# The last block attention of a hybrid kernel: 32-row score matmuls, a gate added by TensorE, part of the weights on GpSimd, and projections in halves

## The diff under test

The keys are kept without the zeros: `k3` has 33 columns for each block, made on all 128 partitions at once, and each group's scores come from a matmul of 32 rows and 33 columns (32 of them for a unit instead of 8). Scores of a unit lie in four banks, one set for all units. The gate is transposed once, and TensorE adds gate times values in the same accumulation as weights times values, on a bank that a matmul with zeros clears first. Adding the node's share and scaling go to GpSimd for the first three units and stay on VectorE for the fourth. The q and k projections, the making of q and k, and the output projection work by halves of the columns. VectorE's order of work is written out by unit.

```diff
@@ -272,17 +272,20 @@
         msk = late[:, 3 * P:3 * P + BL * KN].rearrange("p (b k) -> p b k", k=KN)
         gate3 = late[:, 6 * P:8 * P].rearrange("p (b k) -> p b k", k=C)
         node_gate = sb("node_gate", [P, BL])
-        added = work[:, 0:BL * G * KN].rearrange("p (b g k) -> p b g k", g=G, k=KN)
-        k3 = work[:, 6 * NT:6 * NT + J * BL * G * KN].rearrange("p (s g k) -> p s g k", g=G, k=KN)
+        added = area(0, 1)[:, 0:BL * KN]
+        gate_tr = area(1, 1)[:, 0:BL * C]
+        mx3 = area(1, 1)[:, N:N + J * 32].rearrange("p (j s) -> p j s", j=J)
+        sm3 = area(1, 1)[:, 2 * N:2 * N + J * 32].rearrange("p (j s) -> p j s", j=J)
+        mean3 = area(1, 1)[:, 3 * N:3 * N + J * BL]
         q3 = area(2, 4).rearrange("p (s h q) -> p s h q", h=H3, q=C)
         v3 = [flat2(dA), flat2(dBu)]
         vm3 = [flat2(hst), flat2(hC)]
-        s3 = [work[:, (14 + 2 * k) * NT:(14 + 2 * k) * NT + G * BL * KN] for k in range(2)]
-        a3 = [area(18 + k, 1) for k in range(2)]
-        at3 = [area(20 + k, 1) for k in range(2)]
+        SC = G * BL * KN
+        k3 = work[:, 6 * NT:6 * NT + J * BL * KN].rearrange("p (s k) -> p s k", k=KN)
+        s3 = [work[:, 6 * NT + (j + 1) * SC:6 * NT + (j + 2) * SC] for j in range(J)]
+        a3 = [area(13 + j, 1) for j in range(J)]
+        at3 = [area(17 + k, 1) for k in range(2)]
         o3 = area(22, 1)
-        mx3 = sb("mx3", [P, 2, 32])
-        sm3 = sb("sm3", [P, 2, 32])
 
 
         NB, NOPS = a["L3_ffn_attn_mask"].shape
...
@@ -944,7 +950,20 @@
             pool.wait_ge(x_new, 2 * 3)
             link(nc.gpsimd.iota(code_base, pattern=[[-4 * NOPS, NB], [-4, NOPS]], base=4 * STEPS,
                                 channel_multiplier=0, allow_small_or_imprecise_dtypes=True))
-            nc.gpsimd.memset(k3, 0.0).then_inc(filled, 1)
+
+            def block_weights(j):
+
+                keys = s3[j].rearrange("p (s k) -> p s k", k=KN)
+                a_ = a3[j].rearrange("p (s k) -> p s k", k=C)
+                pool.wait_ge(s3_sums, j + 1)
+                nc.gpsimd.tensor_tensor(a_, keys[:, :, 0:C], mx3[:, j, :].unsqueeze(2)
+                                        .to_broadcast([P, G * BL, C]), ALU.add).then_inc(a3_node, 1)
+                pool.wait_ge(a3_node, j + 1)
+                nc.gpsimd.tensor_tensor(a_, a_, sm3[:, j, :].unsqueeze(2).to_broadcast([P, G * BL, C]),
+                                        ALU.mult).then_inc(a3_sb, 1)
+
+            for j in range(J - 1):
+                block_weights(j)
 
         @block.scalar
         def _(act):
@@ -1138,25 +1157,24 @@
             norm_steps(5, eps5)
             act.wait_ge(dma_w3, n_w3)
             link(nc.scalar.activation(b_qh[:, :], head_scale[:, :], ACT.Copy, scale=b_q3[:, :]))
-            act.wait_ge(qkv3_ps, 1)
-            for h in range(H3):
-                last = nc.scalar.activation(q3[:, :, h, :], bank(4, 2).rearrange("p (s q) -> p s q", q=C),
-                                            ACT.Identity, bias=b_qh[:, h:h + 1],
-                                            scale=head_scale[:, h:h + 1])
-            last.then_inc(q3_sb, 1)
             for jp in range(2):
+                act.wait_ge(qkv3_ps, jp + 1)
+                for h in range(H3):
+                    last = nc.scalar.activation(q3[:, 2 * BL * jp:2 * BL * (jp + 1), h, :],
+                                                bank(4 + jp).rearrange("p (s q) -> p s q", q=C), ACT.Identity,
+                                                bias=b_qh[:, h:h + 1], scale=head_scale[:, h:h + 1])
+                last.then_inc(q3_sb, 1)
                 act.wait_ge(v3_ps, jp + 1)
                 nc.scalar.activation(v3[jp].rearrange("p (g n) -> p g n", g=G),
                                      bank(4 * jp, 4).rearrange("p (g n) -> p g n", g=G),
                                      ACT.Identity, bias=b_v3[:, :]).then_inc(v3_sb, 1)
-            for jp in range(2):
-                for j in (2 * jp, 2 * jp + 1):
-                    act.wait_ge(s3_shift, j + 1)
-                    nc.scalar.activation(s3[j % 2], s3[j % 2], ACT.Exp).then_inc(s3_exp, 1)
-                for j in (2 * jp, 2 * jp + 1):
-                    act.wait_ge(o3_ps, j + 1)
-                    nc.scalar.activation(o3[:, j * N:(j + 1) * N], bank(4 * (j % 2))[:, 0:N],
-                                         ACT.Copy).then_inc(o3_sb, 1)
+            for j in range(J):
+                act.wait_ge(s3_shift, j + 1)
+                nc.scalar.activation(s3[j], s3[j], ACT.Exp).then_inc(s3_exp, 1)
+            for j in range(J):
+                act.wait_ge(o3_ps, j + 1)
+                nc.scalar.activation(o3[:, j * N:(j + 1) * N], bank(4 + j % 2)[:, 0:N],
+                                     ACT.Copy).then_inc(o3_sb, 1)
 
 
...
@@ -1589,8 +1607,8 @@
                 link(V.tensor_scalar(gate3[:, :, :], gate3[:, :, :], node_gate[:, 0:1], None, ALU.add))
 
                 link(V.tensor_scalar(flat3(msk), flat3(msk), -1.0, 1e30, ALU.add, ALU.mult))
-                spread_g = lambda t: t[:, :, :].unsqueeze(2).to_broadcast([P, BL, G, KN])
-                link(V.tensor_tensor(added, spread_g(msk), spread_g(wgt), ALU.add))
+                link(V.tensor_tensor(added, flat3(msk), flat3(wgt), ALU.add))
+                link(V.transpose(gate_tr, flat3(gate3)))
 
 
...
@@ -1637,59 +1655,79 @@
 
             norm(5)
 
-            dve.wait_ge(qkv3_ps, 1)
-            dve.wait_ge(filled, FILLED["k3"])
-            keys_ps = bank(6, 2).rearrange("p (s k) -> p s k", k=C)
-            link(V.tensor_reduce(mx3[:, 0, :], keys_ps, AX_X, ALU.add))
-            for g in range(G):
-                r = slice(C * g, C * g + C)
-                V.tensor_scalar(k3[r, :, g, 0:C], keys_ps[r, :, :], b_k3[r, :], None, ALU.add)
-                last = V.tensor_scalar(k3[r, :, g, C:KN].rearrange("p s k -> p (s k)"), mx3[r, 0, :], 1.0 / C,
-                                       b_k3[r, :], ALU.mult, ALU.add)
-            last.then_inc(k3_node, 1)
-            for jp in range(2):
+            def block_keys(jp):
+
+                s = slice(2 * BL * jp, 2 * BL * (jp + 1))
+                dve.wait_ge(qkv3_ps, jp + 1)
+                src = bank(6 + jp).rearrange("p (s k) -> p s k", k=C)
+                link(V.tensor_reduce(mean3[:, s], src, AX_X, ALU.add))
+                V.tensor_scalar(k3[:, s, 0:C], src, b_k3[:, :], None, ALU.add)
+                V.tensor_scalar(k3[:, s, C:KN].rearrange("p s k -> p (s k)"), mean3[:, s], 1.0 / C, b_k3[:, :],
+                                ALU.mult, ALU.add).then_inc(k3_node, 1)
+
+            def block_values(jp):
+
                 dve.wait_ge(v3_sb, jp + 1)
                 V.transpose(vm3[jp], v3[jp]).then_inc(vm3_sb, 1)
 
             def block_scores(j):
-                k = j % 2
-                two = lambda t: t.rearrange("p (a t) -> p a t", a=4)
-                keys = s3[k].rearrange("p (s k) -> p s k", k=KN)
+
+                keys = s3[j].rearrange("p (s k) -> p s k", k=KN)
                 dve.wait_ge(s3_ps, j + 1)
-                V.tensor_tensor(two(s3[k]), ps[:, 4 * k:4 * k + 4, 0:2 * G * KN],
-                                two(added.rearrange("p b g k -> p (b g k)")), ALU.add).then_inc(s3_read, 1)
+                V.tensor_tensor(s3[j].rearrange("p (g x) -> p g x", g=G), ps[:, 0:4, 0:BL * KN],
+                                added.unsqueeze(1).to_broadcast([P, G, BL * KN]), ALU.add).then_inc(s3_read, 1)
                 dve.wait_ge(s3_read, j + 1)
-                link(V.tensor_reduce(mx3[:, k, :], keys, AX_X, ALU.max))
-                V.tensor_tensor(keys, keys, mx3[:, k, :].unsqueeze(2).to_broadcast([P, G * BL, KN]),
+                link(V.tensor_reduce(mx3[:, j, :], keys, AX_X, ALU.max))
+                V.tensor_tensor(keys, keys, mx3[:, j, :].unsqueeze(2).to_broadcast([P, G * BL, KN]),
                                 ALU.subtract).then_inc(s3_shift, 1)
 
-            def block_probs(j):
-                k = j % 2
-                keys = s3[k].rearrange("p (s k) -> p s k", k=KN)
-                a_ = a3[k].rearrange("p (s k) -> p s k", k=C)
+            def block_sums(j):
+
+                keys = s3[j].rearrange("p (s k) -> p s k", k=KN)
                 dve.wait_ge(s3_exp, j + 1)
-                link(V.tensor_reduce(sm3[:, k, :], keys, AX_X, ALU.add))
-                link(V.reciprocal(sm3[:, k, :], sm3[:, k, :]))
-                link(V.tensor_scalar(mx3[:, k, :], keys[:, :, C:KN].rearrange("p s k -> p (s k)"), 1.0 / C, None,
-                                     ALU.mult))
-                link(V.tensor_tensor(a_, keys[:, :, 0:C], mx3[:, k, :].unsqueeze(2)
-                                     .to_broadcast([P, G * BL, C]), ALU.add))
-                link(V.tensor_tensor(a_, a_, sm3[:, k, :].unsqueeze(2).to_broadcast([P, G * BL, C]), ALU.mult))
-                four = a3[k].rearrange("p (b g k) -> p b g k", g=G, k=C)
-                link(V.tensor_tensor(four, four, gate3[:, :, :].unsqueeze(2).to_broadcast([P, BL, G, C]),
```

(140 more changed lines are left out.)

## What the kernel has to compute

```python
kv = jnp.concatenate([x_blk, block_node], axis=2)      # 32 keys and their mean
qkv_q  = x_blk @ qkv_w + qkv_b
qkv_kv = kv @ qkv_w + qkv_b
...
scores = jnp.einsum('bnqhd,bnkhd->bnqkh', q, k) * scale
scores = scores + w_bias[None, :, :, :, None]
scores = jnp.where(mask == 0, neg, scores)
attn_probs = jax.nn.softmax(scores, axis=3)            # 4 heads, 33 keys
gate = w_bias[..., None] * gate_w[:, 0] + gate_b
gate = jnp.where(mask[0] == 0, 0.0, gate)[None]
combined = attn_probs + gate
out = jnp.einsum('bnqkh,bnkhd->bnqhd', combined, v).reshape(B, N, C)
return out @ proj_w + proj_b
```

## Baseline

| what | value |
|---|---|
| time, median of 3 | 679.31 us |
| time of the profiled execution | 682.12 us |
| span of its trace | 680.5 us |
| VectorE busy, 551 to 568 us | 11.14 of 17.00 us |
| VectorE busy, 568 to 590 us | 21.42 of 22.00 us |
| VectorE busy, 590 to 620 us | 22.20 of 30.00 us |
| TensorE matmul busy in the same three stretches | 10.63, 5.98, 13.71 us |
| GpSimd busy, 544 to 620 us | 0.00 us |
| granted TensorE clock in the three stretches | 0.80, 0.69, 0.66 |
| first q and k matmul starts / X of this layer starts to be written | 551.18 / 618.29 us |

### Its profile

How to read it: one execution, slowest core, us unless ns; L and a number is a source line. 1 busy time by engine, 2 the same in 40 slices (tenths; PEclk the granted TensorE clock), 3 DMA queues, 4 the chain that set the end, 5 groups by cost and what they waited for, 6 DMA issues and landing times.

```text
span 680.5 us, 8101 instructions
## 1 busy us (share of the span) xinstructions
PE 432.9 (64%) x2954; PEld 224.9 (33%) x2954; DVE 495.4 (73%) x627; ACT 200.9 (30%) x218; POOL 347.6 (51%) x285
## 2 busy tenths in 40 slices
PE   7644864237767667767767897884579953526660
PEld 2431223113222223222222354773355722413220
DVE  2946995699999999999996338997145458996332
ACT  2463692033333233332330544221100062102110
POOL 6626307969999999999994002668820000000000
PEclk8866886659999998999999889555569997758756
DMA  8340020535655555555530000000000000000000
GB/s 283 58 202 0 10 63 16 124 109 143 153 156 149 149 149 143 152 154 146 149 109 0 11 1 2 2 2 1 19 3 0 1 0 1 1 0 1 8 5 31
DMA packets 29252, 46.04 MB, mean 68 GB/s; under 512 B 17878, under 2 KB 19320, under 8 KB 28184
## 3 DMA queue, kind: packets, MB, share of 16 engines
q1 hardware_dynamic: 26776, 45.10, 23.1%
q0 software_dynamic: 2368, 0.37, 0.4%
q10 hardware_dynamic: 64, 0.00, 0.0%
HBM read 43.55 MB, written 1.11 MB: 66 GB/s over the span
## 4 chain that ended last, share of the span: by engine, by line
POOL 30%; PE 22%; DVE 22%; issue 15%; SPq 4%; ACT 4%; DMA 2%; DVEq 0%; POOLq 0%; ACTq 0%
POOL dBu L872 14%; POOL hit L859 9%; PE ps L1875 3%; SPq L651 3%; PE ps L2193 2%; PE ps L2085 2%; PE ps L2182 2%; POOL work L921 2%; POOL work L919 2%; POOL work L908 2%; DMA work<-in_L_attn_edge_index 1%; POOL hst L621 1%; PE ps L2339 1%; PE ps L2329 1%; PE ps L1929 1%
## 5 line engine op out<-in xcount | busy, mean ns | idle before, releaser
L2013 PE MATMUL ps<-hC,ident 128*128 128x512 f32 x256 | 121.4, 596 | 0.0
L1090 ACT ACTIVATE ps<-work,a_neg 128x1020 f32<-128x1020 f32 x64 | 71.3, 1115 | 164.6 <-DVE hst L1432 99.2
L1432 DVE TENSOR_TENSOR_SCAN hst<-ps,dBu 128x1024 f32<-128x1024 f32 x43 | 98.2, 2286 | 3.9 <-ACT ps L1090 1.3
L1997 PE MATMUL ps<-late,pick_state 96*128 96x512 bf16 x128 | 39.5, 391 | 84.5 <-DVE hC L1450 66.4
L872 POOL TENSOR_TENSOR dBu<-work,dA 128x1024 f32<-128x1024 f32 x32 | 75.6, 2362 | 2.8 <-DVE hst L1432 2.2
L872 POOL TENSOR_TENSOR dBu<-work,b_sb 128x1024 f32<-128x1024 f32 x32 | 75.9, 2374 | 0.6
L859 POOL DMA_INDIRECT hit<-in_L_attn_edge_values,tab_i x64 | 63.5, 992 | 12.7 <-issue 10.1
L2013 PEld LDWEIGHTS ps<-hC,ident 128*128 128x128 f32 x256 | 49.2, 192 | 43.4 <-issue 34.3
L1997 PEld LDWEIGHTS ps<-late,pick_state 96*128 96x128 bf16 x128 | 7.8, 97 | 135.3 <-DVE hC L1450 114.6
L1450 DVE TENSOR_TENSOR hC<-hst,ps 128x1024 f32<-128x1024 f32 x43 | 51.4, 1196 | 1.2 <-PE ps L1997 1.2
L1432 DVE TENSOR_TENSOR_SCAN work<-ps,dBu 128x1024 f32<-128x1024 f32 x21 | 48.0, 2286 | 1.4
(11 more groups left out here) (358 smaller groups left out, 866.2 us busy)
## 6 DMA issues: line engine op xcount, KB each, us to landing
b_sb<-b_rows_all SPq DMA_DIRECT2D x64, 256.0 KB
dA<-b_rows_all SPq DMA_DIRECT2D x64, 256.0 KB
work<-in_L_attn_edge_index SPq DMA_DIRECT2D x6, 1024.0 KB, 6.4
dA<-in_L_attn_edge_index SPq DMA_DIRECT2D x1, 1024.0 KB, 10.9
dBu<-in_L_attn_edge_index SPq DMA_DIRECT2D x1, 1024.0 KB, 12.9
hit<-in_L_attn_edge_values,tab_i POOLq DMA_INDIRECT x64
late<-work SPq DMA_DIRECT2D x12, 64.0 KB, 2.0
X<-in_x SPq DMA_DIRECT2D x1, 512.0 KB, 3.9
```

The costliest lines, as they stand in the source:

```text
L1090: nc.scalar.activation(dst[:, :, 1:], src[:, :, 1:], ACT.Exp, scale=a_neg[:, n:n + 1]).then_inc(dA_sb, 1)
L1432: V.tensor_tensor_scan(h_buf[i % 3], dA_ps[k], dBu[:, k, :], 0.0, ALU.mult, ALU.add).then_inc(scan_done, 1)
L1997: last = T.matmul(bank(2 + h), pick_state[:, n, :, :].rearrange("p v i -> p (v i)"), parts[:, j * NT + h * HALF:j * NT + (h + 1) * HALF], ...
L2013: last = T.matmul(bank(6 + h), ident[:, :], hC[:, i % 2, h * HALF:(h + 1) * HALF], start=False, stop=(n == S - 1))
```

## Forecast, written ahead of the run

The prediction took VectorE to bound the kernel where the change acts, until TensorE's end of the layer takes over. It summed 16 + 2 - 4 = 14 us saved, expecting 665 us, range 658 to 671.

## On the chip

New time over old: 0.9734, so faster.

The changed kernel takes 661.65 us (median of 4 runs, 660.32 to 663.25) beside 679.11 us of the kernel before in the same session: a ratio of 0.9734, 95% interval 0.9694 to 0.9773. Its profiled execution took 661.13 us with a span of 659.5 us.

A forecast was written before the change was run, and what follows sets the result against it.

The forecast's parts named there:

- Main cause: VectorE's work: Changed attention layer: VectorE, busy 21.42 of 22.00 us, bounds it; gate additions, share and scale, key copies leaving save about 16 us.
- GpSimd's operations stay hidden.: Share and scale on GpSimd, 1913 ns an operation, about 3.9 us a unit, hidden behind VectorE's work for other units.
- the 7.3 us counted for share and scale: Attention layer: six VectorE operations of 1224 ns, share and scale of three units, leave VectorE, saving 7.3 us.
- TensorE gives back 3 to 5 us at the end.: Layer's end: gate times values adds 64 records a unit, 1.88 to 3.06 us each; TensorE ends the layer, costing 3 to 5 us.
- 3.8 us from key copies and 2 us from the halves.: Keys: four copies (5.1 us) become one, saving 3.8 us; halves start keys, q and values earlier, 2 us more.
- The way to the other side: At each unit, VectorE idles some 4 us four times, TensorE at half clock: about 681 us, no faster; within 0.5% had 0.03.

## Review

### Why the forecast of a faster kernel was right, and what it mis-sized

The forecast was 665 us (658 to 671), measured were 661.65 us. It said that VectorE bounds the attention layer that was changed, the layer before the last, that about 16 us of its work leave, that the halves give 2 us, and that 3 to 5 us come back because TensorE, now with the gate's matmuls, would end the layer.

**Main cause: VectorE's work. Right.** The layer fell from 75.73 to 57.44 us while VectorE's busy time in it fell from 57.11 to 43.84 us, 13.3 of the 18.3 us. (From the layer's first score addition to its last transpose of weights it is busy without a gap.) With share, scale and gate all put back on VectorE the layer took 65.56 us, 8.1 us longer, with 8.5 us more VectorE busy time. That is the largest single part of the gain: the gate 5.3 us of it, share and scale 2.8 us. In the stretch from the first score addition to the last weight transpose alone, which VectorE fills, the gate is worth 5.0 us and share and scale 3.9 us.

**"GpSimd's operations stay hidden." This step failed.** GpSimd took 1912 ns each, as priced, and nothing waited for its results. But three VectorE operations that began during one of them were held until it ended: two subtractions took 2.69 and 2.62 us instead of 1.26 us, and an operation on 32 columns 1.44 instead of 0.12 us, 4.1 us in all. With two transposes moved ahead of the subtractions these took 1.22 and 1.45 us, and with nothing on GpSimd 1.26 us each, the small operation 0.12 us. Of the 7.3 us counted for share and scale, 2.8 us were measured (3.9 us in the stretch that VectorE fills). The Trainium skill, page "SBUF — State Buffer", section "Who interferes with whom", has such a rule: "A DVE instruction with two SBUF inputs contends with a GpSimd instruction that reads SBUF". By the rules of that section a subtraction of two SBUF operands waits until the GpSimd operation ends, while a maximum or a transpose, with one input, does not. The trace agrees: the maximum ran beside GpSimd in 1.25 us and the transpose of a unit's weights in 1.23 us. The held operation on 32 columns has one tensor input only; that it waited for GpSimd is shown, why it did no run here isolates.

**"TensorE gives back 3 to 5 us at the end." This step failed, with the wrong sign.** 64 output records were priced at 1.88 to 3.06 us, as the old loop had them; the new loop goes round the four column groups, and they took 1.08 us, at a granted clock of 0.50. With the loops turned back alone, 64 records took 3.06 us at that clock and 1.77 us at a clock of 1.00, and the layer 61.43 us, 4.0 us longer. The diff showed the turned loops, and the old rate should not have been carried over. From the end of the last weight transpose to the end of X the kernel went from 7.77 to 4.62 us: 3.2 us gained where 4 us had been charged. With the loops turned back it was 8.61 us, 0.8 us more than before the change, with the last output matmuls at a granted clock of 1.00. So the loop order is 4.0 of the 7.2 us that the charge was off, and even with the old order the end did not grow by 4 us. Half of the output projection had also been done earlier; its share was not measured by itself. The Trainium skill, page "TensorEngine Tiling (Array Packing)", section "Key Properties", says that different tiles can load weights and multiply in parallel. The 1.08 us against 3.06 us at the same clock agree.

**"3.8 us from key copies and 2 us from the halves." The sum was near, the split was wrong.** In the new front VectorE waits 4.38 us for the first scores, which come behind ScalarE's q and v. With the old block-diagonal keys alone the first score addition came 1.07 us later and the layer took 59.30 us, 1.9 us more, of which 0.77 us is a gap on TensorE that ends on no wait; with q and k taken whole alone it took 61.84 us, 4.4 us more. The copies fitted into the wait that the halves had left; ScalarE's four q operations in halves, 2.79 us for the first half against 4.49 us whole, set the front. Together that is 6.3 us against 5.8 forecast; that the sum came near is luck, as one part was 1.9 us for 3.8 and the other 4.4 us for 2.

**Why 661.65 and not 665.** The layer gained 18.3 us where 14 were summed. In the forecast's terms: about 7 us more at the end of the layer (3.2 gained for 4 charged), 4.1 us less in VectorE's held operations, and the small rest in both directions. The two large errors have opposite signs, so it is in part luck that the forecast came so near. The measured medians differ by 17.5 us. Parts undone one at a time give 2.8 + 5.3 + 4.0 + 1.9 + 4.4 = 18.4 us, but they need not add up so; no run undid several of them together except gate, share and scale.

**The way to the other side did not come.** It had been feared that one set of score banks and GpSimd would leave VectorE idle 4 us at each unit. VectorE waited for scores once, 4.38 us, and for no result of GpSimd.

### What to carry to other kernels

When matmuls use 32 columns of the array, look at the order of the loops, and at the granted clock, before carrying a measured rate over: the same 64 records cost 1.08 us or 3.06 us at a clock of 0.50. Work given to GpSimd is priced by what VectorE does at that moment, too: put reductions, transposes and reads of PSUM beside it, and subtractions of two SBUF operands behind it (1.26 us there, up to 2.69 us beside it here). Operations that are taken off an engine in a stretch where it waits for another buy little, as here the key copies, of which 3.8 us left VectorE and at most 1.9 us of the layer's length; find first which engine ends the wait.

### What the runs showed of the hardware that was not expected

- Three VectorE operations that began during a GpSimd operation of 1.91 us ended with it (an operation on 32 columns, 1.44 us for 0.12 us) or 1.1 us after it (two subtractions of two SBUF operands, 2.69 and 2.62 us for 1.26 us); a reduction, a reciprocal, a transpose and an addition from PSUM beside it took their normal times (1.25, 0.35, 1.23 and 1.24 us).
- Output matmuls of 128 rows and 32 columns: 64 records going round the four column groups took 1.08 us at a granted clock of 0.50 and 0.76 us at 1.00; one group after another, in the same places of the kernel, 3.06 us and 1.77 us.
- A kernel that differed only in the attention layer's front had a last layer of 68.0 instead of 61.0 us, with 27 instead of 19 packets on one instruction queue: unchanged code can get slower when the code ahead of it changes. The cause is open.
